# A gated cross-attention block on Trainium2: q's stack transfers issued from ScalarE's queue

## The chip, the cores and the metric

The kernel runs on one core of a Trainium2 chip. The metric is the device time of one execution in microseconds. It is written in Bass, with one instruction stream for each engine (TensorE, VectorE, ScalarE, GpSimd, SyncE), which meet only through semaphores.

## The reference

For 32 batch rows of 256 tokens and 512 features, the kernel computes a gated cross-attention and a gated feed-forward block, both with a residual:

```python
x = x + tanh(g_xattn[0]) * xattn(layernorm(x), ctx_1024, ctx_1024, mask, Wq, Wk, Wv, Wo, bo)
x = x + tanh(g_ffn[0]) * ffn(layernorm(x), w_gate, w_up, w_down)

def xattn(Q, K, V, mask, ...):          # 16 heads of 32 features
    q, k = apply_rope(Q @ Wq.T), apply_rope(K @ Wk.T)
    v = V @ Wv.T
    scores = q k^T / sqrt(32), masked by mask and causally
    return (softmax(scores) @ v) @ Wo.T + bo

def ffn(x, wg, wu, wd):                  # hidden width 1536, weights are integers / 127
    return (silu(x @ wg.T) * (x @ wu.T)) @ wd.T
```

## The kernel before, in words

There are two phases. attention_phase goes through the 32 batch rows and writes each row's result to x2_scratch; ffn_phase reads it back. The change is in the attention phase alone.

Precision: every matmul operand is split into a rounded part (hi) and the rest (lo), and a product is three matmuls (hi hi, hi lo, lo hi). For the scores the three are done in one: q_stack and k_stack are tiles of 96 partitions, with three blocks of 32 features for each head: q has (hi, hi, lo), k has (hi, lo, hi). They are filled by DMA from SBUF to SBUF. The projected and rotated q lies in qt_hi and qt_lo, the same for k. stack_half(name, b, u) moves one half (u = 0 or 1, eight heads) of one of the two tensors for row b: six transfers of 128 KB, three blocks by two halves of a block (odd), all on SyncE's queue. It waits for rope_split (GpSimd has written both parts) and for scored (TensorE has read what the old contents were wanted for), and every transfer adds 16 to stacked, on which TensorE waits ahead of head 0 or head 8 of the row (score, L734 and L735).

Each engine's stream is written out by hand. In attention, body(b) has 16 steps s, one a head. In step s TensorE scores head s+1, transposes the probabilities of head s-2 (L750, into one bank probt_ps), multiplies with v every fourth step (L768, L772), and does a slice of a projection for another row: q of row b+1 in steps 0 to 3 (L674), v of b+1 in steps 4 to 7 (L704), o of b-1 in steps 8 to 11 (L704), k of b+2 in steps 12 to 15 (L674). L720 transposes the normalised x of b+2 in steps 12 and 14.

ScalarE in step s copies the transposed probabilities of head s-2 (L405; every fourth one is VectorE's), takes the exponentials of head s (L390, two and their sums), and in some steps rounds or copies a tile (L428 in steps 0, 4, 8, 12, L439 in steps 1, 5, 12, 14, L420 in 6 and 8, L412 in 13 and 15). TensorE can only transpose the next head when the copy of the last is out of probt_ps, and needs the exponentials of the head it transposes.

GpSimd goes through one long list a row: rope of k for b+1, first half (L321, L327, L329), split_out(b-1, 2) (L343), rope of k, second half, residual(b-1) (L337: adds the gated bias to x_res once the load of x_res has landed), rope of q, first half, split_out(b-1, 3), rope of q, second half, inverse_std and normalise of x for b+2 (L305, L312), split_ctx(b+2) (L299, writes ctx_lo), split_out(b, 0 and 1). Nothing in the list is passed over. project_along("o", b-1, ...) waits for out_split, which split_out(b-1, 3) completes; project_across("k", b+2, ...) waits for ctx_split, which split_ctx(b+2) completes.

SyncE's body(b) is also a list:

```python
stack_half("k", b, 1)
stack_half("q", b, 1)
load_x(b + 2)          # x_raw, 512 KB
load_ctx(b + 2)        # ctx_raw, 512 KB
load_residual(b + -1)  # x_res, 512 KB
stack_half("k", b + 1, 0)
stack_half("q", b + 1, 0)
load_mask(b + 2)
store_x2(b + -1)
```

The line numbers are those of the kernel before.

Of the kernel before, what the change touches and what calls it, by code (L numbers as in the profile page):

```python
# [8 lines left out]
F32 = mybir.dt.float32  # L9
# [8 lines left out]
H, DH = 16, 32  # L18
# [10 lines left out]
HALF_HEADS = H // 2  # L29
# [38 lines left out]
def each_batch(body):  # L68

    for row in range(B):  # L70
        body(Batch(row))


def attention_phase(nc, x, ctx_t, mask, g_xattn, wq_t, wk_t, wv_t, wo_t, bo, cos, sin, causal, ident, x2_dram):
# [4 lines left out]
    with ExitStack() as ctx:  # L79
        def sb(name, shape, dt=F32):  # L80
            return ctx.enter_context(nc.sbuf_tensor(name, shape, dt))
# [4 lines left out]
        def sem(name):  # L86
            return ctx.enter_context(nc.semaphore(name))
# [26 lines left out]
        t_hi = {n: sb(f"{n}t_hi", [P, KT, S], F32R) for n in "qk"}  # L114
        t_lo = {n: sb(f"{n}t_lo", [P, KT, S], F32R) for n in "qk"}
        stack = {n: sb(f"{n}_stack", [STACK, H, S], F32R) for n in "qk"}
# [51 lines left out]
        rope_split = {n: sem(f"{n}_rope_split") for n in "qk"}  # L168
        stacked = {n: [sem(f"{n}_stacked{u}") for u in range(2)] for n in "qk"}
        v_copied = sem("v_copied")  # L170

        scored = sem("scored")
# [31 lines left out]
        @block.sync  # L204
        def _(sp):
            for dst, src in ((identity, ident), (cos_sb, cos), (sin_sb, sin), (causal_sb, causal)):
                sp.dma_start(dst[:], src).then_inc(consts_loaded, 16)
            sp.dma_start(gate[:, :], g_xattn.to_broadcast([P, 1])).then_inc(consts_loaded, 16)
            sp.dma_start(gate_bo[:, :], bo.to_broadcast([P, D])).then_inc(consts_loaded, 16)

            def load_weight(n):
                if n >= 2:

                    sp.wait_ge(weight_split, n - 1)
                rows = list(weights.values())[n].rearrange("(k p) n -> p k n", p=P)
                sp.dma_start(w_stage[n % 2], rows).then_inc(weight_loaded[n], 16)

            def load_x(b):
                if b.exists:
                    tokens = x[b.row].rearrange("(t p) d -> p t d", p=P)  # L220

                    sp.wait_ge(xn_ready, b.count(TT, 0))
                    sp.dma_start(x_raw[:, :, :], tokens).then_inc(x_loaded, 16)

            def load_residual(b):
                if b.exists:
                    tokens = x[b.row].rearrange("(t p) d -> p t d", p=P)

                    sp.wait_ge(x2_stored, b.count(16, 0))
                    sp.dma_start(x_res[:, :, :], tokens).then_inc(res_loaded, 16)  # L230

            def load_ctx(b):
                if b.exists:
                    features = ctx_t[b.row].rearrange("(k p) s -> p k s", p=P)

                    sp.wait_ge(ctx_split, b.count(1, 0))
                    sp.dma_start(ctx_raw[:, :, :], features).then_inc(ctx_loaded, 16)

            def load_mask(b):
                if b.exists:  # L240
                    keys = mask[b.row:b.row + 1, :].to_broadcast([P, S])

                    sp.wait_ge(pad_ready, b.count(1, 0))
                    sp.dma_start(mask_int[:, :], keys).then_inc(mask_loaded, 16)

            def stack_half(name, b, u):

                if b.exists:

                    sp.wait_ge(rope_split[name], b.count(2, u + 1))  # L250

                    sp.wait_ge(scored, (b + -1).count(H, 8 * u + 8))
                    parts = {"q": (t_hi["q"], t_hi["q"], t_lo["q"]), "k": (t_hi["k"], t_lo["k"], t_hi["k"])}[name]
                    for block_no, src in enumerate(parts):
                        for odd in range(2):
                            row = block_no * DH + odd * DH // 2
                            sp.dma_start(stack[name][row:row + DH // 2, HALF_HEADS * u:HALF_HEADS * (u + 1), :].bitcast(F32),
                                         src[:, 2 * u + odd, :].bitcast(F32)).then_inc(stacked[name][u], 16)

            def store_x2(b):  # L260
                if b.exists:
                    tokens = x2_dram[b.row].rearrange("(t p) d -> p t d", p=P)
                    sp.wait_ge(x2_ready, b.count(TT, TT))
                    sp.dma_start(tokens, x_res[:, :, :]).then_inc(x2_stored, 16)

            def body(b):
                stack_half("k", b, 1)
                stack_half("q", b, 1)
                load_x(b + 2)
                load_ctx(b + 2)  # L270
                load_residual(b + -1)
                stack_half("k", b + 1, 0)
                stack_half("q", b + 1, 0)
                load_mask(b + 2)
                store_x2(b + -1)

            load_weight(0)
            load_weight(1)
            load_x(Batch(0))
            load_ctx(Batch(0))  # L280
            load_mask(Batch(0))
            load_weight(2)
            load_weight(3)
            body(Batch(-1))
            each_batch(body)
            body(Batch(B))
            sp.wait_ge(x2_stored, 16 * B)

# [82 lines left out]
        def _(act):  # L371
# [8 lines left out]
            def exponentials(b, h):  # L380
                if not b.exists:
                    return
                g, q = divmod(h, HG)

                if q == 0:

                    act.wait_ge(rcp_done, b.count(HG, g - 1))
                act.wait_ge(masked, b.count(H, h + 1))
                for t, (lo, hi) in enumerate(((0, P), (P, 3 * P))):
                    last = nc.scalar.activation(prob[:, h % 4, lo:hi], prob[:, h % 4, lo:hi], ACT.Exp,  # L390
                                                bias=neg_max[:, h % 4, t:t + 1], scale=-1.0,
                                                accum_out=row_sum[:, g % 2, t, q:q + 1])
                last.then_inc(exp_done, 1)

            def copy_probt(b, h):
                if not b.exists or dve_copies(h):
                    return

                if b.is_first:

                    act.wait_ge(weight_split, 4)

                act.wait_ge(pv_done, b.count(HG, h // HG - 1))
                act.wait_ge(prob_transposed, b.count(H, h + 1))
                nc.scalar.activation(probt[:, h % 8, :], probt_ps[:, 0:3 * P], ACT.Copy).then_inc(probt_copied_act, 1)  # L405
# [9 lines left out]
            def copy_v(b, t):  # L415
                if b.exists:

                    act.wait_ge(pv_done, b.count(HG, -HG))
                    act.wait_ge(projected["v"], b.count(TT, t + 1))
                    nc.scalar.activation(v_sb[:, b.c, t, :], proj_ps[t][:, :], ACT.Copy).then_inc(v_copied, 1)  # L420

            def copy_rcp(b, g):
                if not b.exists:
                    return

                act.wait_ge(out_scaled, b.count(KT, g))
                act.wait_ge(pv_done, b.count(HG, g + 1))
                nc.scalar.activation(rcp_across[:, :], out_ps[g % 2][:, S:2 * S], ACT.Copy).then_inc(rcp_copied, 1)  # L428

            def round_out(b, g):  # L430
                if not b.exists:
                    return

                if g < 2:
                    act.wait_ge(out_half_read, b.count(1, 0))
                else:
                    act.wait_ge(projected["o"], b.count(TT, 0))
                act.wait_ge(out_scaled, b.count(KT, g + 1))
                nc.scalar.activation(ot_hi[:, g, :], out_sb[:, g % 2, :], ACT.Copy).then_inc(out_rounded, 1)  # L439

            def body(b):
                for s in range(H):
                    copy_probt(*b.head(s - 2))
                    if s % HG == 0:
                        copy_rcp(*b.group(s // HG - 2))
                    exponentials(b, s)
                    if s in (6, 8):
                        copy_v(b + 1, (s - 6) // 2)
                    if s in (13, 15):
                        round_x(b + 2, (s - 13) // 2)  # L450
                    if s in (1, 5):
                        round_out(b + -1, 2 + s // 4)
                    if s in (12, 14):
                        round_out(b, (s - 12) // 2)

# [783 lines left out]
```

## Time and profile before

| | us |
|---|---|
| median of 3 runs | 2594.0 (2593.01 to 2596.64) |
| the profiled execution | 2592.9 |
| its span, first to last instruction | 2591.1 |
| attention phase, about | 0 to 1425 |
| TensorE busy | 2381.0 (92%) |
| VectorE busy | 1474.6 (57%) |
| ScalarE busy | 1133.8 (44%) |
| GpSimd busy | 873.5 (34%) |

Busy shares are averages over two stages with different loads: GpSimd works in attention alone. TensorE's busy time is modelled from the starts of pipelined matmuls. Register, semaphore and DMA-issuing instructions aren't counted as busy. A batch row of attention takes some 42 us. The rows below are from one row of the steady part, from 604 to 656 us, unless they say otherwise; step 0 of that row begins on TensorE at 615.18.

### The profile page before, as it was taken

The page shows a single profiled execution, that of the slowest core. Times are in us where ns is not written, and L with a number is a line of the kernel's source. Part 1 is how long each engine was busy: PE and PEld are TensorE (multiplying, and loading weights), DVE is VectorE, ACT ScalarE, POOL GpSimd, SP SyncE. Part 2 cuts the span into 40 slices and gives each one's busy share as a digit, 9 for nine tenths or more (in the row PEclk, how much of TensorE's full clock was granted, in tenths as well). Part 3 has the DMA queues.
Part 4 walks back from the last instruction along what each step waited for, and adds up shares of the span by engine and source line. Part 5 has one row for each costly group of instructions (what it writes and reads, how often), then busy time and mean ns, then how long its engine had stood idle before and what let it go on. Part 6 is the DMA issues. An engine that isn't in the chain of part 4 may idle for free. (4 is left out here: it accounts for less than half of the span.)

```text
span 2591.1 us, 51224 instructions
## 1 busy us (share of the span) xinstructions
PE 2381.0 (92%) x17786; PEld 2126.0 (82%) x17786; DVE 1474.6 (57%) x4769; ACT 1133.8 (44%) x3691; POOL 873.5 (34%) x838
## 2 busy tenths in 40 slices
PE   3989889998989898988996899999999999999999
PEld 3777777787878787777774789999999999999998
DVE  3656566666566665656563745555555555555554
ACT  1556555555555565656564622222222222222222
POOL 5566665656565666666561000000000000000000
PEclk9999999999999999999997899999999999999999
DMA  6778787777877787878783400000000000010000
GB/s 152 114 119 139 122 139 120 134 135 117 135 117 141 121 139 115 140 119 138 120 121 70 162 34 33 21 29 34 34 33 34 33 18 34 33 34 34 33 28 22
DMA packets 180867, 223.52 MB, mean 86 GB/s; under 512 B 16512, under 2 KB 135808, under 8 KB 180608
## 3 DMA queue, kind: packets, MB, share of 16 engines
q1 hardware_dynamic: 180608, 220.20, 45.8%
q8 instruction: 146, 2.39, 0.4%
q14 instruction: 113, 0.93, 0.2%
HBM read 85.92 MB, written 33.55 MB: 46 GB/s over the span
## 5 line engine op out<-in xcount | busy, mean ns | idle before, releaser
L1129 PE MATMUL gu_ps<-ffn_xt_hi,ffn_hi 128*128 128x256 f32 x3072 | 500.1, 285 | 8.2 <-issue 4.8
L1129 PE MATMUL gu_ps<-ffn_xt_lo,ffn_hi 128*128 128x256 f32 x3072 | 493.1, 283 | 0.0
L390 ACT ACTIVATE prob<-prob,neg_max 128x128 f32<-128x128 f32 (+1 forms) x1024 | 454.6, 448 | 87.5 <-DVE neg_max L547 85.1
L945 ACT ACTIVATE th<-gu_ps 128x256 f32<-128x256 f32 x384 | 148.0, 385 | 765.6 <-PE gu_ps L1129 765.6
L1129 PEld LDWEIGHTS gu_ps<-ffn_xt_hi,ffn_hi 128*128 128x128 f32 x3072 | 444.2, 191 | 38.9 <-issue 9.2
L1039 DVE SCALAR_TENSOR_TENSOR silu<-th,gu_ps 128x256 f32<-128x256 f32 x384 | 161.7, 421 | 493.2 <-ACT th L945 493.2
L1129 PEld LDWEIGHTS gu_ps<-ffn_xt_lo,ffn_hi 128*128 128x128 f32 x3072 | 423.8, 191 | 0.0
L405 ACT ACTIVATE probt<-probt_ps 128x384 f32<-128x384 f32 x384 | 188.8, 492 | 465.0 <-PE probt_ps L750 463.1
L925 POOL TENSOR_TENSOR ffn_rstd<-ffn_var_eps,ffn_minus_half 128x2 f32<-128x2 f32 x32 | 22.7, 709 | 1093.9 <-DVE ffn_var_eps L1021 1093.9
L547 DVE CUSTOM_DVE_ANT_0 prob<-score_ps,mask_sb 128x128 f32<-128x128 f32 (+1 forms) x1024 | 319.5, 349 | 23.4 <-PE score_ps L735 21.9
L1141 PE MATMUL down_ps<-ffn_hi,hid_lo 128*128 128x512 f32 x768 | 304.7, 397 | 0.0
L1141 PE MATMUL down_ps<-ffn_hi,hid_hi 128*128 128x512 f32 x768 | 302.4, 394 | 0.4 <-DVE hid_lo L1052 0.4
L750 PE MATMUL probt_ps<-identity,prob 128*128 128x128 f32 x1536 | 268.2, 285 | 4.5 <-ACT probt L405 2.9
L321 POOL TENSOR_TENSOR rope_sum<-rope_sum,rope_sin 128x256 f32<-128x256 f32 x256 | 203.7, 816 | 117.3 <-DVE rope_sin L500 117.3
L390 ACT ACTIVATION_READ_ACCUMULATOR prob<-prob,neg_max 128x1 f32 x1024 | 194.9, 190 | 0.0
L674 PE MATMUL proj_ps<-ctx_hi,wk_hi 128*128 128x256 f32 x512 | 157.8, 308 | 38.9 <-issue 38.9
L582 DVE TENSOR_TENSOR out_sb<-out_ps,rcp_across 128x256 f32<-128x256 f32 x128 | 54.3, 424 | 230.2 <-ACT rcp_across L428 230.2
L343 POOL TENSOR_TENSOR ot_lo<-out_sb,ot_hi 128x256 fp32r<-128x256 f32 x128 | 93.9, 733 | 242.4 <-ACT ot_hi L439 241.7
L750 PEld LDWEIGHTS probt_ps<-identity,prob 128*128 128x128 f32 x1536 | 163.3, 144 | 6.4 <-ACT probt L405 4.0
L704 PE MATMUL proj_ps<-wo_hi,ot_hi 128*128 128x512 f32 x256 | 117.3, 458 | 51.8 <-issue 51.8
L1052 DVE TENSOR_TENSOR hid_lo<-hid,hid_hi 128x256 fp32r<-128x256 f32 x384 | 162.9, 424 | 1.5 <-ACT hid_hi L950 0.6
L674 PE MATMUL proj_ps<-xnt_hi,wq_hi 128*128 128x256 f32 x512 | 153.8, 300 | 9.7 <-DVE rope_sin L500 9.7
(103 smaller groups left out, 5186.3 us busy)
## 6 DMA issues: line engine op xcount, KB each, us to landing
k_stack<-kt_hi SPq DMA_DIRECT2D x256, 128.0 KB, 4.6
q_stack<-qt_hi SPq DMA_DIRECT2D x256, 128.0 KB, 5.5
x_raw<-in_x SPq DMA_DIRECT2D x32, 512.0 KB, 8.6
ctx_raw<-in_ctx_t SPq DMA_DIRECT2D x32, 512.0 KB, 9.5
k_stack<-kt_lo SPq DMA_DIRECT2D x128, 128.0 KB, 4.7
q_stack<-qt_lo SPq DMA_DIRECT2D x128, 128.0 KB, 6.2
x_res<-in_x SPq DMA_DIRECT2D x32, 512.0 KB, 10.2
x_scratch<-x_res SPq DMA_DIRECT2D x32, 512.0 KB, 2.8
```

Source lines behind the costliest of these rows:

```text
L321: last = nc.gpsimd.tensor_tensor(rope_sum[:, u, odd, :], rope_sum[:, u, odd, :], rope_sin[:, u, 1 - odd, :], ALU.add)
L390: last = nc.scalar.activation(prob[:, h % 4, lo:hi], prob[:, h % 4, lo:hi], ACT.Exp, bias=neg_max[:, h % 4, t:t + 1], scale=-1.0, accum_ou ...
L405: nc.scalar.activation(probt[:, h % 8, :], probt_ps[:, 0:3 * P], ACT.Copy).then_inc(probt_copied_act, 1)
L547: last = nc.vector.tensor_tensor_reduce(out=prob[:, n, lo:hi], in0=score_ps[h % 2][:, lo:hi], in1=mask_sb[:, b.c, lo:hi], scale=-SCALE, sc ...
L674: last = nc.tensor.matmul(proj_ps[u][:, tile * S:(tile + 1) * S], wt[:, k, cols], mv[:, k, :], start=(i == 0), stop=(i == len(steps) - 1))
L704: last = nc.tensor.matmul(proj_ps[t][:, :], st[:, k, t * P:(t + 1) * P], mv[:, k, :], start=(i == 0), stop=(i == n - 1))
L750: last = nc.tensor.transpose(probt_ps[:, k * P:(k + 1) * P], prob[:, h % 4, k * P:(k + 1) * P], identity[:, :])
L945: nc.scalar.activation(th[:, k % 2, :], gu_ps[k % 3][:, 0:S], ACT.Tanh, scale=0.5 * DEQ).then_inc(tanh_done, 1)
L1039: nc.vector.scalar_tensor_tensor(silu2[:, k % 2, :], th[:, k % 2, :], 1.0, gu_ps[k % 3][:, 0:S], ALU.add, ALU.mult).then_inc(silu_done, 1)
L1052: nc.vector.tensor_tensor(hid_lo[:, k % 3, :], hid[:, k % 2, :], hid_hi[:, k % 3, :].bitcast(F32), ALU.subtract).then_inc(hid_split, 1)
L1129: last = nc.tensor.matmul(gu_ps[k % 3][:, w * S:(w + 1) * S], weights[:, k, w, i * P:(i + 1) * P], xt[:, b.c, i, :], start=(n == 0), stop= ...
L1141: last = nc.tensor.matmul(down_ps[b.c][t][:, :], hid_part[:, k % 3, t * P:(t + 1) * P], weights[:, k, WD, :], start=(k == 0 and n == 0), s ...
```

## The change

q's stack transfers are taken out of SyncE's list. stack_keys does for k what stack_half did. stack_queries(b, u, block_no) is new in ScalarE's stream: it waits for the same two semaphores and issues the two transfers of one block. It is called in steps 0, 1 and 2 for the second half of row b, and in steps 9, 10 and 11 for the first half of row b+1, after the exponentials and roundings of the step. The transfers themselves, their sources, targets, sizes and semaphores are the same.

```diff
@@ SyncE
-            def stack_half(name, b, u):
+            def stack_keys(b, u):
                 if b.exists:
-                    sp.wait_ge(rope_split[name], b.count(2, u + 1))
+                    sp.wait_ge(rope_split["k"], b.count(2, u + 1))
                     sp.wait_ge(scored, (b + -1).count(H, 8 * u + 8))
-                    parts = {"q": (t_hi["q"], t_hi["q"], t_lo["q"]), "k": (t_hi["k"], t_lo["k"], t_hi["k"])}[name]
-                    for block_no, src in enumerate(parts):
+                    for block_no, src in enumerate((t_hi["k"], t_lo["k"], t_hi["k"])):
...
             def body(b):
-                stack_half("k", b, 1)
-                stack_half("q", b, 1)
+                stack_keys(b, 1)
                 load_x(b + 2)
                 load_ctx(b + 2)
                 load_residual(b + -1)
-                stack_half("k", b + 1, 0)
-                stack_half("q", b + 1, 0)
+                stack_keys(b + 1, 0)
                 load_mask(b + 2)
                 store_x2(b + -1)
@@ ScalarE
+            def stack_queries(b, u, block_no):
+
+                if b.exists:
+
+                    act.wait_ge(rope_split["q"], b.count(2, u + 1))
+
+                    act.wait_ge(scored, (b + -1).count(H, 8 * u + 8))
+                    src = (t_hi["q"], t_hi["q"], t_lo["q"])[block_no]
+                    for odd in range(2):
+                        row = block_no * DH + odd * DH // 2
+                        nc.scalar.dma_start(stack["q"][row:row + DH // 2, HALF_HEADS * u:HALF_HEADS * (u + 1), :].bitcast(F32),
+                                            src[:, 2 * u + odd, :].bitcast(F32)).then_inc(stacked["q"][u], 16)
+
             def body(b):
                 for s in range(H):
...
                     if s in (1, 5):
                         round_out(b + -1, 2 + s // 4)
+                    if s < 3:
+                        stack_queries(b, 1, s)
+                    if s in (9, 10, 11):
+                        stack_queries(b + 1, 0, s - 9)
                     if s in (12, 14):
                         round_out(b, (s - 12) // 2)
```

## Rows read from the trace of the kernel before

**Rows 1.** Windows, steady attention: busy us (instructions) by engine, clock, DMA share, GB/s.

```profile
120.00:1350.00 1230.00, 1108.16 (x8854) 953.51 (x8852) 764.46 (x2949) 718.48 (x2569) 768.95 (x730) 0.98 0.78 128
```

**Rows 2.** Waits of TensorE, 60 to 1425 us: total us, times, longest.

```profile
PE proj_ps L704 <- issue: 51.8, 30, 2.4
PE proj_ps L674 <- issue: 38.9, 31, 1.7
...
PE probt_ps L750 <- ACT probt L405: 2.9, 6, 0.6
```

**Rows 3.** Timeline, TensorE, one batch row: start, us, engine, line, operation, idle before.

```profile
624.81 0.51 PE L750 MATMUL probt_ps<-identity,prob 128*128 128x128 f32 x3
...
630.39 0.28 PE L734 MATMUL score_ps<-k_stack,q_stack 96*128 96x256 f32 x1
...
633.86 0.51 PE L750 MATMUL probt_ps<-identity,prob 128*128 128x128 f32 x3
636.23 0.48 PE L704 MATMUL proj_ps<-wo_hi,ot_hi 128*128 128x512 f32 x1 [1.86 <-issue]
...
647.62 0.36 PE L674 MATMUL proj_ps<-ctx_hi,wk_hi 128*128 128x256 f32 x1 [1.71 <-issue]
```

**Rows 4.** Timeline, GpSimd, the same batch row.

```profile
623.26 1.29 POOL L329 TENSOR_TENSOR kt_lo<-rope_sum,kt_hi 128x512 fp32r<-128x512 f32 x1
629.42 2.39 POOL L337 TENSOR_TENSOR x_res<-x_res,gate_bo 128x1024 f32<-128x1024 f32 x1 [4.87 <-DMA x_res<-in_x]
...
635.40 0.73 POOL L343 TENSOR_TENSOR ot_lo<-out_sb,ot_hi 128x256 fp32r<-128x256 f32 x1
...
645.18 2.35 POOL L299 TENSOR_TENSOR ctx_lo<-ctx_raw,ctx_hi 128x1024 fp32r<-128x1024 f32 x1
```

**Rows 5.** Waits of GpSimd, 60 to 1425 us.

```profile
POOL x_res L337 <- DMA x_res<-in_x: 143.5, 31, 7.5
```

**Rows 6.** Timeline, SyncE's DMA queue, the same batch row.

```profile
609.78 1.20 SPq L257 DMA_DIRECT2D k_stack<-kt_hi  x2
...
613.91 2.65 SPq L257 DMA_DIRECT2D q_stack<-qt_hi  x4
...
619.11 0.53 SPq L230 DMA_DIRECT2D x_res<-in_x  x1
...
635.47 2.48 SPq L257 DMA_DIRECT2D q_stack<-qt_hi  x4
```

**Rows 7.** Windows of 2 us, the same batch row.

```profile
616.00:618.00 2.00, 1.81 (x16) 1.84 (x17) 1.76 (x10) 1.68 (x6) 1.74 (x3) 1.00 1.17 127
...
624.00:626.00 2.00, 2.00 (x16) 1.87 (x16) 0.00 (x0) 0.58 (x2) 0.55 (x1) 1.00 1.06 346
```

**Rows 8.** DMA issues of 609.7-610.3, 613.1-613.9, 617.2-617.9, 619.1-619.6: count, KB, us to landing.

```profile
k_stack<-kt_hi SPq DMA_DIRECT2D x1, 128.0 KB, 3.3
...
k_stack<-kt_hi SPq DMA_DIRECT2D x2, 128.0 KB, 5.3
...
q_stack<-qt_lo SPq DMA_DIRECT2D x2, 128.0 KB, 7.6
...
x_res<-in_x SPq DMA_DIRECT2D x1, 512.0 KB, 10.2
```

**Rows 9.** Timeline, ScalarE, the same batch row.

```profile
617.49 0.19 ACT L390 ACTIVATION_READ_ACCUMULATOR prob<-prob,neg_max 128x1 f32 x1
618.45 0.49 ACT L405 ACTIVATE probt<-probt_ps 128x384 f32<-128x384 f32 x1 [0.77 <-PE probt_ps L750]
...
620.03 0.39 ACT L390 ACTIVATE prob<-prob,neg_max 128x128 f32<-128x128 f32 x1
...
622.33 0.49 ACT L405 ACTIVATE probt<-probt_ps 128x384 f32<-128x384 f32 x1 [1.33 <-PE probt_ps L750]
...
638.49 0.49 ACT L405 ACTIVATE probt<-probt_ps 128x384 f32<-128x384 f32 x1 [1.91 <-PE probt_ps L750]
```

**Rows 10.** Line L257, 120 to 1350 us: duration ns min/median/max of one issue.

```profile
L257 SPq DMA_DIRECT2D q_stack<-qt_hi x232: 547/604/1948, 130.8 to 1333.9; - x116
```

More of the change, by code:

```diff
@@ L244, in load_mask @@
                     sp.dma_start(mask_int[:, :], keys).then_inc(mask_loaded, 16)
-            def stack_half(name, b, u):
+            def stack_keys(b, u):
                 if b.exists:
-                    sp.wait_ge(rope_split[name], b.count(2, u + 1))
+                    sp.wait_ge(rope_split["k"], b.count(2, u + 1))
                     sp.wait_ge(scored, (b + -1).count(H, 8 * u + 8))
-                    parts = {"q": (t_hi["q"], t_hi["q"], t_lo["q"]), "k": (t_hi["k"], t_lo["k"], t_hi["k"])}[name]
-                    for block_no, src in enumerate(parts):
+                    for block_no, src in enumerate((t_hi["k"], t_lo["k"], t_hi["k"])):
                         for odd in range(2):
                             row = block_no * DH + odd * DH // 2
-                            sp.dma_start(stack[name][row:row + DH // 2, HALF_HEADS * u:HALF_HEADS * (u + 1), :].bitcast(F32),
-                                         src[:, 2 * u + odd, :].bitcast(F32)).then_inc(stacked[name][u], 16)
+                            sp.dma_start(stack["k"][row:row + DH // 2, HALF_HEADS * u:HALF_HEADS * (u + 1), :].bitcast(F32),
+                                         src[:, 2 * u + odd, :].bitcast(F32)).then_inc(stacked["k"][u], 16)
             def store_x2(b):
```

## The prediction, made before the change was run

> **What bounds the kernel now.** I first cut the span into its stages. Attention runs to about 1425 us and its steady part has TensorE 90% busy, ScalarE 58%, and the DMA engines at 0.78 of their time [rows 1]. The rest is the feed-forward phase; the change doesn't touch it. So the question is what TensorE waits for in the other tenth of attention. Its waits over all 32 rows [rows 2] put 51.8 us ahead of L704 (o's projection, once a batch row) and 38.9 us ahead of L674 (nearly all ahead of k's projection), both with the releaser "issue", which names nobody. ScalarE's probability copies cost it only 2.9 us in all.
>
> To find who ends the two unnamed waits I put one batch row of TensorE [rows 3] beside the same stretch of GpSimd [rows 4]. TensorE is through the transposes of step 8 at about 634.3 and starts o's projection only at 636.23. The code says it needs out_split; GpSimd's ot_lo ends at 635.40 + 0.73 = 636.13. k's projection starts at 647.62; GpSimd's ctx_lo ends at 645.18 + 2.35 = 647.53. So both waits are for GpSimd. From 629.42 on GpSimd works without a pause up to ctx_lo. Ahead of 629.42 it stands still: k's kt_lo is done at 624.55, and the residual addition waits for the load of x_res, 4.87 us here, 143.5 us in 31 rows [rows 4, 5]. So 51.8 / 30 = 1.7 us and 38.9 / 31 = 1.26 us a row on TensorE hang on the landing of x_res.
>
> Why is x_res late? SyncE's queue [rows 6]: six k transfers from 609.78, six q transfers from 613.91, x_raw, ctx_raw, and x_res at 619.11. It lands 10.2 us later, 629.3. And the DMA engines are full in between: their share is over 1 both while stacks move (127 GB/s) and while loads move (346 GB/s) [rows 7]. The landings give a ledger [rows 8]: the last k transfer (issued at 613.2) lands at 613.2 + 5.3 = 618.5, the last q transfer at 617.2 + 7.6 = 624.8, x_res at 629.3. Six q transfers take 6.3 us, 1.05 each; the three loads 4.5 us, 1.5 each.
>
> **The change part by part.**
>
> *Removed from SyncE.* Twelve issues a row. Six of them stand ahead of x_res, so its load is issued 6 x 0.604 = 3.6 us earlier [rows 10], at 615.5. Issuing earlier alone is worth nothing, as the engines are full; what counts is what stands ahead of x_res: with q behind it, it would land at 618.5 + 4.5 = 623.0; with all of q still ahead, at 629.3.
>
> *Where q's bytes go.* ScalarE's step 0 ends its exponentials at 617.49 + 0.19 = 617.7 [rows 9] and then issues the first pair. From issue to first byte a lone transfer takes 3.3 - 1.05 = 2.2 us [rows 8], so pair 1 reaches the DMA engines at 619.9, when about 1.4 us of the 4.5 us of loads are done. The two queues must share the engines. Pair 2 is issued after step 1, from about 620.6, so its bytes come at 622.8; pair 3 is issued from 622.9, so at 625.1. Ends: only pair 1 gets in ahead, x_res lands at 625.1; pairs 1 and 2 both do, 627.2; all three, 629.3. I take pair 1 and most of pair 2, 626.9, that is 2.4 us earlier, since pair 2 arrives with x_res well under way.
>
> *What 2.4 us is worth.* GpSimd's chain from the residual to ctx_lo moves up by 2.4 us; it is free at 624.55, and in this row it waits for nothing else between 629.42 and ctx_lo; VectorE's inputs to rope and to the normalisation could only bind it if it moved up by much more. The wait at L704 goes whole (1.7 us), TensorE comes to k's projection 1.7 us sooner, and of that wait 1.26 - (2.4 - 1.7) = 0.56 us stays. Gain 2.4 us a row, 30 rows: 72 us. Ends: 4.2 us or more (first pair only) takes all of it, 2.96 us a row, 51.8 + 38.9 = 91 us; 0 us if all of q still goes first.
>
> *Added to ScalarE.* Two issues in each of six steps of sixteen, 7.3 us a row by SyncE's price of 604 ns each (547 to 1948) [rows 10]; no row shows an issue on ScalarE. Its nearest bounds are zero (hidden while ScalarE's last exponential runs) and 1.95 us; I take 0.61, SyncE's median for the same transfer. Behind the issues wait the probability copy of the next step, which lets TensorE transpose the next head, and the exponentials. Step by step, steps 0 to 3: step 0 ends at 617.7, issues to 618.9; step 1 (copy, exponentials, rounding: 1.6 us, as from 618.45 to 620.03) to 620.5, issues to 621.7; step 2 (exponentials alone, 0.88) to 622.6, issues to 623.8; step 3's copy then ends at 624.3 instead of 622.8 [rows 9]. TensorE asks for it at 624.81 [rows 3], in step 4. 0.5 us of slack are left, and step 4 ScalarE has caught up. In steps 9 to 11 the same sum runs from 638.49: 1.3 us of copy and exponentials, 1.2 of issues, 0.9 of exponentials, 1.2 of issues and the copy's 0.5 end at 643.6. TensorE asks for that copy some 1.1 us before it comes to k's projection, which is at 647.62 - 1.71 = 645.9, so at 644.8; with the wait at L704 gone both sides of this move up together. So the cost on the path is nil at 0.61; with the jitter of issues I put 0.1 us a row, 4 us with startup and the last rows.
>
> *The waits that move.* rope_split of q's first half is met at 635.4 (SyncE's q issue at 635.47 [rows 6]), 3.5 us before ScalarE asks in step 9, at 638 or later; the second half and scored are met long before. So ScalarE issues without standing. The first half's last pair is issued by 644 and lands by 648; it is read some 3 us and more after that. The second half's last pair is the tight one: issued by 623.8, and the engines have worked off everything by 629.3; score(8) reads it at 630.39 [rows 3]. 1.1 us of margin.
>
> *Sum.* The profiled execution took 2592.9 us (span 2591.1). 2592.9 - 72 + 4 = 2525. The median of the runs is 2594.0, 1.1 above: 2526.
>
> A rule of the Trainium skill speaks against this. "DMA: Bandwidth & Descriptors", Issuing engines are not separate DMA queues, says that transfers from several engines run on the same 16 DMA engines and interleave, so that a second issuing engine saves only issue time. The trace agrees that the engines are shared and full here [rows 7]. By that rule alone the 3.6 us of earlier issue would be hidden behind the same bytes, and the sum would be about 2593; my sum rests on the order of the bytes, not on more bandwidth.
>
> **Rivals.**
>
> *The bytes don't change places* (2594, range 2585 to 2602). If q's packets are served so readily that x_res still comes last, it lands at 629.3 and both waits stay. For: full DMA engines, and pair 1 and 2 come before the loads are through. Against: the loads have 1.4 us alone, and pair 3 reaches the engines after 625.
>
> *q's second half comes late* (about 2552). If loads push q back or ScalarE's issues take 0.8 us, the last pair lands 1 us after 630.39, and each row loses 1.0 us ahead of score(8): gain 1.4 a row, 42 us. Against: 1.1 us of margin.
>
> *ScalarE becomes the bound* (slower, about 2670). The copy of step 3 ends at 620.5 + 6 issues + 0.2 for the semaphores; it must be there at 624.81, so TensorE starts to wait at 0.68 us an issue. At 1.2 us, which single rows of SyncE exceed, it waits 6 x 0.52 = 3.1 us after steps 0 to 2 and some 1.9 us after 9 to 11: 5.0 - 2.4 = 2.6 us a row lost, 78 us. The break-even is at about 1.0 us an issue. For: ScalarE does more than SyncE, and the order behind it is strict. Against: nothing in an issue depends on who sends it, and SyncE's median is 0.604.
>
> **How the numbers follow.** Forecast 0.68 (own range 2500 to 2545). Late q 0.08. Bytes in the same order 0.12: 0.03 of it faster, 0.07 same, 0.02 slower. ScalarE the bound 0.12, all slower. A measurement of this kernel tells about 0.2%, 5 us, from no change. Faster 0.79, same 0.07, slower 0.14. Range 2500 (all 91 us, and 3 more) to 2602, which takes in the second and first rivals and leaves out the third and the tail of the first.
>
> **What would show it.** x_res landing 2 to 4 us earlier relative to the last k issue; GpSimd's wait for it down from 4.7 us to under 2.5; the wait ahead of L704 gone and that ahead of L674 about halved. ScalarE's issues near 0.6 us each; waits of TensorE for ScalarE's copy still of a few us in all. I am wrong if the waits of L750 for ScalarE's copy or of L734 for q_stack grow to tens of us, or if GpSimd's wait for x_res stays at 4.7 us.

## The result, and the profile after

The changed kernel takes 2495.5 us (median of 4 runs, 2494.21 to 2497.36) against 2594.8 for the kernel before; the ratio is 0.9618, 95% interval 0.9601 to 0.9635. That is 99 us faster; 68 were forecast, and the time lies 4.5 us under the range. In the profiled executions the span fell from 2591.1 to 2495.6, by 95.5 us. A batch row of attention went from 42.2 to 38.9 us (mean of 28 rows, from one k projection to the next), by 3.3 us.

The page of the changed kernel: span, TensorE's line, and the DMA queues (packets, MB, share of 16 engines). q10 is ScalarE's queue, which the kernel before didn't have.

```profile
span 2495.6 us, 51352 instructions
...
PE 2355.0 (94%) x17786; PEld 2111.2 (85%) x17786; DVE 1440.3 (58%) x4769; ACT 1133.4 (45%) x3691; POOL 876.7 (35%) x838
...
q1 hardware_dynamic: 125312, 169.85, 30.0%
q10 hardware_dynamic: 55296, 50.36, 14.5%
```

The waits of TensorE in attention (total us, times, longest). L688 is k's projection, L718 o's and L764 the transposes, which were L674, L704 and L750 [rows 2]:

```profile
PE proj_ps L688 <- issue: 20.6, 31, 1.7
...
PE probt_ps L764 <- ACT probt L402: 2.8, 6, 0.6
PE proj_ps L718 <- issue: 2.4, 1, 2.4
```

The wait ahead of o's projection is gone but for one time, 51.8 to 2.4 us. The one ahead of k's projection fell from 38.9 to 20.6. Together 67.7 us. Waits for ScalarE's copies are as they were, 2.8 us.

GpSimd's waits, where [rows 5] had 143.5 us for x_res:

```profile
POOL rstd L302 <- DVE var_eps L505: 34.7, 28, 4.4
...
POOL x_res L334 <- DMA x_res<-in_x: 9.4, 11, 2.7
```

and its timeline in one batch row (the row's first k issue is at 649.48), to be laid beside [rows 4]:

```profile
663.69 1.29 POOL L326 TENSOR_TENSOR kt_lo<-rope_sum,kt_hi 128x512 fp32r<-128x512 f32 x1
664.94 2.40 POOL L334 TENSOR_TENSOR x_res<-x_res,gate_bo 128x1024 f32<-128x1024 f32 x1
...
676.43 1.22 POOL L302 TENSOR_TENSOR rstd<-var_eps,minus_half 128x2 f32<-128x2 f32 x1 [1.24 <-DVE var_eps L505]
...
681.94 2.38 POOL L296 TENSOR_TENSOR ctx_lo<-ctx_raw,ctx_hi 128x1024 fp32r<-128x1024 f32 x1
```

The residual addition now starts as k's kt_lo ends, without a wait. Further down is a wait that the kernel before hardly had: 1.24 us for VectorE's var_eps, ahead of rstd. ctx_lo ends at 684.32, and k's projection starts at 684.42.

SyncE's queue in the same row, and the landing of x_res:

```profile
649.48 1.20 SPq L256 DMA_DIRECT2D k_stack<-kt_hi  x2
...
654.48 0.51 SPq L230 DMA_DIRECT2D x_res<-in_x  x1
```

```profile
x_res<-in_x SPq DMA_DIRECT2D x1, 512.0 KB, 10.2
```

x_res lands at 654.48 + 10.2 = 664.7, 15.2 us after the first k issue; in the kernel before it was 629.3 - 609.8 = 19.5 [rows 6, 8]. The forecast had 17.1. Over all rows of the steady part the medians are 15.1 and 20.0. What the DMA engines moved in between (windows of 2 us: busy us and instructions of TensorE, its weight loads, VectorE, ScalarE and GpSimd, then clock, DMA share and GB/s; stacks alone moved 127 and loads alone 346 in [rows 7]):

```profile
658.00:660.00 2.00, 2.00 (x20) 2.00 (x19) 2.00 (x11) 1.22 (x5) 1.81 (x2) 1.00 1.09 363
660.00:662.00 2.00, 2.00 (x20) 2.00 (x19) 1.22 (x5) 1.42 (x7) 1.48 (x3) 1.00 1.09 330
662.00:664.00 2.00, 2.00 (x28) 1.46 (x27) 1.89 (x10) 1.24 (x5) 1.79 (x4) 1.00 1.15 132
```

q's first pair was issued from 657.26, so its bytes could have been served from 659.5 on. Still the rate stays that of loads until 662. By queue, the traffic from 657.3 to 661.2, and then from 661.5 to 663.2:

```profile
q1 hardware_dynamic: 977, 1.41, 105.2%
```

```profile
q10 hardware_dynamic: 272, 0.25, 113.2%
...
q1 hardware_dynamic: 4, 0.01, 2.2%
```

Up to 661.2 not one packet of q had moved: the three loads went almost whole ahead of it. Only the last four packets of x_res moved among q's. Its landing, 15.2 us after the first k issue, is what the forecast had for one pair ahead of it (625.1 - 609.8 = 15.3), but no pair went ahead.

ScalarE, same row, steps 0 and 1 (ACTq rows are its DMA issues), and the price of one issue there, to go with [rows 9, 10]:

```profile
657.10 0.41 ACT L387 ACTIVATE prob<-prob,neg_max 128x128 f32<-128x128 f32 x1
657.26 0.55 ACTq L448 DMA_DIRECT2D q_stack<-qt_hi  x1
...
657.50 0.50 ACT L387 ACTIVATE prob<-prob,neg_max 128x256 f32<-128x256 f32 x1
657.85 0.62 ACTq L448 DMA_DIRECT2D q_stack<-qt_hi  x1
...
658.87 0.49 ACT L402 ACTIVATE probt<-probt_ps 128x384 f32<-128x384 f32 x1 [0.78 <-PE probt_ps L764]
```

```profile
L448 ACTq DMA_DIRECT2D q_stack<-qt_hi x228: 554/568/908, 131.8 to 1223.8; - x114
```

An issue takes 0.57 us in ScalarE's stream and starts while the exponentials ahead of it still run. The next copy, at 658.87, waits for TensorE anyway.

### The profile page after: what moved, and what is told of

It is laid out like the page before. It is cut to its first block and busy times, and to the rows that moved or that the text cites. A ratio compares the mean times of both kernels' runs of the same rounds, so it can differ in the third digit from the quotient of the medians.

```text
span 2495.6 us, 51352 instructions
## 1 busy us (share of the span) xinstructions
PE 2355.0 (94%) x17786; PEld 2111.2 (85%) x17786; DVE 1440.3 (58%) x4769; ACT 1133.4 (45%) x3691; POOL 876.7 (35%) x838
## 5 line engine op out<-in xcount | busy, mean ns | idle before, releaser
L1143 PEld LDWEIGHTS gu_ps<-ffn_xt_hi,ffn_hi 128*128 128x128 f32 x3072 | 444.3, 191 | 38.9 <-issue 9.2
L764 PE MATMUL probt_ps<-identity,prob 128*128 128x128 f32 x1536 | 264.8, 282 | 4.5 <-ACT probt L402 2.8
L318 POOL TENSOR_TENSOR rope_sum<-rope_sum,rope_sin 128x256 f32<-128x256 f32 x256 | 193.8, 777 | 117.7 <-DVE rope_sin L514 117.7
L688 PE MATMUL proj_ps<-ctx_hi,wk_hi 128*128 128x256 f32 x512 | 156.8, 306 | 20.6 <-issue 20.6
L764 PEld LDWEIGHTS probt_ps<-identity,prob 128*128 128x128 f32 x1536 | 161.4, 142 | 6.3 <-ACT probt L402 4.0
L688 PE MATMUL proj_ps<-xnt_hi,wq_hi 128*128 128x256 f32 x512 | 153.9, 301 | 9.7 <-DVE rope_sin L514 9.7
L1155 PEld LDWEIGHTS down_ps<-ffn_hi,hid_hi 128*128 128x128 f32 x768 | 146.1, 190 | 17.0 <-DVE hid_lo L1066 1.0
```

The lines of the kernel that those rows point to most:

```text
L318: last = nc.gpsimd.tensor_tensor(rope_sum[:, u, odd, :], rope_sum[:, u, odd, :], rope_sin[:, u, 1 - odd, :], ALU.add)
L688: last = nc.tensor.matmul(proj_ps[u][:, tile * S:(tile + 1) * S], wt[:, k, cols], mv[:, k, :], start=(i == 0), stop=(i == len(steps) - 1))
L764: last = nc.tensor.transpose(probt_ps[:, k * P:(k + 1) * P], prob[:, h % 4, k * P:(k + 1) * P], identity[:, :])
L1143: last = nc.tensor.matmul(gu_ps[k % 3][:, w * S:(w + 1) * S], weights[:, k, w, i * P:(i + 1) * P], xt[:, b.c, i, :], start=(n == 0), stop= ...
L1155: last = nc.tensor.matmul(down_ps[b.c][t][:, :], hid_part[:, k % 3, t * P:(t + 1) * P], weights[:, k, WD, :], start=(k == 0 and n == 0), s ...
```

## The experiments

All ratios are to the kernel before, and were measured together with it. Its own median was 2594.8 us with the changed kernel, 2589.1 with the first, second, third and fifth runs and 2593.8 with the others, so runs of different sets are compared by their ratios.

**One. The order alone, without ScalarE.** In the kernel before, the load of x_res goes ahead of q's second half:

```diff
             def body(b):
                 stack_half("k", b, 1)
+                load_residual(b + -1)
                 stack_half("q", b, 1)
                 load_x(b + 2)
                 load_ctx(b + 2)
-                load_residual(b + -1)
```

> The kernel before (all of q's transfers on SyncE's queue, none on ScalarE's), with one call moved: the load of x_res goes ahead of q's second half in SyncE's list. Theory 1 (the gain comes from x_res landing before GpSimd asks for it, not from ScalarE's queue): x_res lands near 10 us after the first k issue instead of 19.5, GpSimd doesn't wait for it, and the time is that of the changed kernel, 2495, within 8 us. Rival (two queues carry more, or SyncE's freed issue time is what counts): the time stays at 2595 or gets back less than half of the 99 us.

2492.7 us, ratio 0.9623 (0.9607 to 0.9639), against 0.9618 for the changed kernel. The waits of TensorE and GpSimd:

```profile
PE proj_ps L674 <- issue: 18.3, 31, 1.7
```

```profile
POOL rstd L305 <- DVE var_eps L491: 40.4, 30, 4.4
...
POOL x_res L337 <- DMA x_res<-in_x: 2.9, 1, 2.9
```

Moving one line in SyncE's list gives the whole gain with nearly the same waits left over. x_res lands still earlier, 10.4 us after the first k issue in one row (issued at 651.74, landed by 658.28, first k issue at 647.91), and that brings nothing more. So ScalarE's queue as such brings nothing that can be told from noise. What the change does for the time is that it takes q's second half out from in front of x_res. The Trainium skill's rule that was set against the change, in "DMA: Bandwidth & Descriptors", Issuing engines are not separate DMA queues, says that a second issuing engine saves issue time only; this run agrees with it as far as the queue goes (0.9623 without the second queue, 0.9618 with it).

**Two and three. The order undone, with q left on ScalarE.** In the changed kernel:

```diff
             def load_residual(b):
                 if b.exists:
+                    if (b + 1).exists:
+                        sp.wait_ge(scored, (b + 1).count(H, 6))
```

The third run has 5 for 6.

> The changed kernel, with SyncE waiting for the score of the row's head 5 (scored, 6 heads) ahead of the load of x_res, so that it lands about 20 us after the first k issue, as in the kernel before; q stays on ScalarE's queue. Theory 1: the whole gain goes, 2590 to 2610, with GpSimd's wait for x_res back at about 5 us a row, the wait ahead of o's projection back, and TensorE's spells at the lower clock back too (12 in the kernel before, one in the changed kernel, in the steady part). Rival (x_res is only one of several gains from the second queue): at most half goes, under 2545.

> As the run before, but held only till the score of head 4 (scored, 5 heads), some 3 us sooner, so x_res lands 16.5 to 18 us after the first k issue: 2 to 3 us behind GpSimd. Theory 1: GpSimd waits 2 to 3 us a row, 1 us or less of it reaches TensorE after the slack that var_eps leaves, 2500 to 2550. Rival (the second queue itself): 2495.

With 6: 2579.6 us, ratio 0.9954 (0.9937 to 0.9971). With 5: 2573.6, ratio 0.9930 (0.9913 to 0.9946). So of the 3.8% that the change gained, 3.4 and 3.1 are lost again. TensorE's and GpSimd's waits with 6 (here L720 is o's projection, L690 k's):

```profile
PE proj_ps L690 <- issue: 47.8, 30, 1.7
PE proj_ps L720 <- issue: 47.1, 31, 2.8
```

```profile
POOL x_res L336 <- DMA x_res<-in_x: 136.2, 31, 6.8
```

The two waits are back, 94.9 us in all against 90.7 in the kernel before, and so is GpSimd's, 136.2 against 143.5. What stands behind x_res in SyncE's list isn't held up: the next k issue comes 19.9 us after the first one in both (669.81 here, 669.33 in the changed kernel). With 5 I had expected x_res to land 1.5 to 3 us sooner. It didn't:

```profile
645.99 1.20 SPq L258 DMA_DIRECT2D k_stack<-kt_hi  x2
...
658.88 0.37 SPq L232 DMA_DIRECT2D x_res<-in_x  x1
```

```profile
x_res<-in_x SPq DMA_DIRECT2D x1, 512.0 KB, 6.4
```

It was issued at 658.88, after q's six transfers had been issued on the other queue (the last of them landed at 664.2), and landed at 665.3, 19.3 us after the first k issue. With 6 it was issued 3.1 us later in the row (665.92, the first k issue at 649.95), when q was nearly through, and GpSimd could start on it at 669.54, 19.6 us after. So this load, issued behind q, landed behind q although the two were on different queues. In the changed kernel x_res is issued 2.8 us ahead of q's first pair, and nearly all its bytes go first. As a test of a smaller delay the third run failed, since it gave nearly the same delay twice; as a test of what sets the landing it is the clearest row of the study.

The second run stayed under the 2590 to 2610 expected for it, the third came out over its 2500 to 2550. Part of the gain that both kept is clock, which comes next.

**Four. Does TensorE's idling cost clock?** The parts so far don't add up: 67.7 us of waits had gone, and 95.5 us of span. In the kernel before, the granted clock (third column from the end) fell to half for 3.4 us at a time. One such spell, windows of 2 us:

```profile
602.00:604.00 2.00, 0.66 (x5) 0.41 (x4) 0.97 (x2) 1.84 (x7) 2.00 (x1) 1.00 0.00 0
604.00:606.00 2.00, 1.63 (x11) 1.66 (x12) 0.78 (x6) 0.10 (x1) 0.97 (x2) 0.85 0.49 185
606.00:608.00 2.00, 2.00 (x11) 2.00 (x11) 0.00 (x0) 0.50 (x2) 0.00 (x0) 0.50 0.21 77
608.00:610.00 2.00, 2.00 (x15) 1.79 (x13) 0.62 (x2) 1.35 (x5) 0.00 (x0) 0.80 0.00 0
```

k's projection starts at 604.37 after its wait; the clock is down, at 1.2 of 2.4 GHz, from about 605.4 to 608.8. In windows of 2 us from 120 to 1240 us there are 11 such spells in the kernel before, costing 18.8 us (the sum of 2 us times one minus the clock), 1 in the changed kernel (1.7 us), none in the first run, and 4 and 5 in the second and third (6.8 and 8.5 us). Against the kernel before, the second run so spent 12.0 us less on the lower clock and 4.2 more on the two waits, out of 10.9 us less span; the third 10.3 less on the clock, with the waits the same, out of 17.1. The rest of both, 3 and 7 us, isn't explained. Three of the 11 follow a wait ahead of k's projection, eight one ahead of o's. After those eight, TensorE comes late to k's projection and finds little to wait for. Two waits of such a row of the kernel before, with a spell from about 510 to 513 between them:

```profile
508.55 0.48 PE L704 MATMUL proj_ps<-wo_hi,ot_hi 128*128 128x512 f32 x1 [1.86 <-issue]
...
519.88 0.36 PE L674 MATMUL proj_ps<-ctx_hi,wk_hi 128*128 128x256 f32 x1 [0.24 <-issue]
```

In rows without a spell the second is 1.71. In the second and third runs spells followed waits printed at 1.71 to 1.86. To see whether the waits bring them, the fourth run leaves the waits of the kernel before and gives TensorE something to do in them:

```diff
+            def fill(tile):
+                for i in range(8):
+                    nc.tensor.matmul(tile[:, 0:S], w_hi["q"][:, 0, 0:P], w_hi["k"][:, 0, 0:S], start=True, stop=True)
...
                         pe.wait_ge(weight_split, 4)
-                        pe.wait_ge(out_split, b.count(KT, KT))

                         if (b + 2).exists:
                             pe.wait_ge(v_copied, (b + 2).count(TT, t + 1))
+                            if t == 0:
+                                fill(proj_ps[t])
                         else:
                             pe.wait_ge(x2_ready, (b + -1).count(TT, t + 1))
+                        pe.wait_ge(out_split, b.count(KT, KT))
```

and the same ahead of ctx_split for k's first half.

> The kernel before, with eight extra matmuls of 256 columns on TensorE in each of the two waits (ahead of o's and ahead of k's projection), into the projection's own bank ahead of its first real matmul, so they change no result and end before out_split and ctx_split come (8 x 0.12 = 1.0 us in waits of 2 us). Theory 2 (the waits also cost time through the granted clock, which falls to half for about 3.4 us after some of k's waits, 11 times in the steady part): with TensorE working in part of the waits the spells get fewer, 0 to 4, and the time falls by 10 to 18 us, ratio 0.993 to 0.996, although there is more work. Rival (the spells have nothing to do with the waits): as many spells, ratio 1.000 or above.

2586.6 us (10 runs, against 13 of the kernel before at 2593.8), ratio 0.9973 (0.9963 to 0.9982). No spell is left from 120 to 1240 us, and GpSimd still waits 138.8 us for x_res. What is left of the two waits, which the trace now names, and the clock at the same place of the row:

```profile
PE proj_ps L680 <- POOL ctx_lo L299: 23.7, 31, 1.3
PE proj_ps L712 <- POOL ot_lo L343: 21.4, 27, 2.9
```

```profile
602.00:604.00 2.00, 1.26 (x11) 1.06 (x11) 1.53 (x5) 1.53 (x7) 2.00 (x2) 1.00 0.00 0
604.00:606.00 2.00, 2.00 (x19) 2.00 (x19) 0.21 (x3) 0.00 (x0) 0.41 (x1) 1.00 0.69 262
```

More work, and 7 us less time. So the spells come of the idle time in the waits (of o's more often than of k's, which alone the expectation named), and the clock is a term of its own. It brought less than the 10 to 18 us expected. The two waits of the row at 508 us say why: GpSimd sets the time at which k's projection can start, so a spell ahead of it only shortens the wait there. Eight of the 11 spells are mostly paid out of the next wait (1.71 - 0.24 = 1.5 of their 1.7 us each). 3 x 1.7 + 8 x 0.2 = 6.7 us are left on the path, against 7 measured.

**Five and six. How much can ScalarE's stream hide?** All six issues in one step, then four in one and two in the next:

```diff
-                    if s < 3:
-                        stack_queries(b, 1, s)
-                    if s in (9, 10, 11):
-                        stack_queries(b + 1, 0, s - 9)
+                    if s == 0:
+                        for block_no in range(3):
+                            stack_queries(b, 1, block_no)
+                    if s == 9:
+                        for block_no in range(3):
+                            stack_queries(b + 1, 0, block_no)
```

> The changed kernel, with the six transfers of each half of q issued in one step (steps 0 and 9) instead of two in each of three steps. Theory A (issues take ScalarE's stream in order, 0.6 us each, hidden only as far as exponentials already dispatched still run): six take 3.6 us, the next probability copy comes 2 us late, TensorE waits for it 1.2 us, twice a row: 2560 to 2575. Theory B (ScalarE's issues run beside its work): 2495, within 5 us.

The second of the two:

```diff
+                    if s == 0:
+                        stack_queries(b, 1, 0)
+                        stack_queries(b, 1, 1)
+                    if s == 1:
+                        stack_queries(b, 1, 2)
...
```

> The changed kernel, with q's issues four in one step and two in the next (steps 0 and 1, 9 and 10), between the changed kernel's two in each of three and the run that had six in one, which cost 1.6 us a row. Working: four issues end 2.4 us after they start at step 0's exponentials, the next copy is 0.8 us late and is done just as TensorE asks for it. Theory A with that slack: 2495 to 2503. Rival (every issue beyond two costs its 0.6 us): half of the block's loss, 2515 to 2525.

Six in one: 2546.0 us, ratio 0.9824 (0.9807 to 0.9841), 2.1% or 53 us above the changed kernel, and less than the 2560 to 2575 expected. Four and two: 2504.5, ratio 0.9657 (0.9638 to 0.9675), 0.4% or 10 us above, a little more than the 2495 to 2503 expected from the slack. The waits of TensorE for ScalarE's copy, first with six, then with four:

```profile
PE probt_ps L766 <- ACT probt L402: 50.2, 38, 2.2
```

```profile
PE probt_ps L770 <- ACT probt L402: 7.4, 14, 1.4
```

and ScalarE's step 0 with six:

```profile
641.49 0.56 ACTq L448 DMA_DIRECT2D q_stack<-qt_hi  x1
...
642.08 0.62 ACTq L448 DMA_DIRECT2D q_stack<-qt_hi  x1
...
642.79 1.26 ACTq L448 DMA_DIRECT2D q_stack<-qt_hi  x2
644.15 1.21 ACTq L448 DMA_DIRECT2D q_stack<-qt_lo  x2
645.47 0.49 ACT L402 ACTIVATE probt<-probt_ps 128x384 f32<-128x384 f32 x1 [3.15 <-PE score_ps L751]
```

Issues do block: the next copy stands behind them until 645.47, 2.5 us after TensorE's transposes for it (642.49 + 0.51), and TensorE then waits 1.41 us at its next transposes. It costs 1.6 us a row and not twice that: in the row looked at, the block of step 9 leaves TensorE no wait. So the prediction was right to put the copies behind the issues, and the change's two issues a step are hidden. At what price an issue would stop being hidden (0.68 us in the prediction) no run measured.

**Seven and eight. What is left ahead of k's projection?** In the changed kernel GpSimd waits for var_eps. VectorE's variance(b + 2) moves one step up:

```diff
                     if s in (6, 7):
                         statistics(b + 2, s - 6)
+                    if s == 7:
+                        variance(b + 2)
...
-                    if s == 8:
-                        variance(b + 2)
```

> The changed kernel, with VectorE's variance(b+2) moved from step 8 (behind scale_out, which waits for ScalarE's copy) to the end of step 7. In the changed kernel GpSimd waits 1.2 us a row for var_eps, and TensorE still waits 0.66 us a row (20.6 us) ahead of k's projection. Theory 1 (with x_res early, var_eps is what GpSimd's chain to ctx_lo hangs on): GpSimd's wait for var_eps goes, TensorE's wait ahead of k's projection falls under 5 us, and the time falls by 15 to 22 us, ratio to the kernel before 0.953 to 0.956. Rival (that wait hangs on the length of GpSimd's own work): same as the changed kernel, 0.962.

The eighth run has the same edit in the first run's kernel.

> The kernel before with the load of x_res ahead of q's second half on SyncE's queue and variance(b+2) in step 7; nothing on ScalarE's queue. Theory 1: as the run before, 0.953 to 0.956. Rival: statistics wait for x_raw, which lands last in this order, and var_eps gains nothing: 0.962.

On the changed kernel: 2469.3 us, ratio 0.9522 (0.9502 to 0.9542). On the first run's kernel, with nothing on ScalarE's queue: 2464.5, ratio 0.9500 (0.9482 to 0.9519). GpSimd's waits with the changed kernel's queues:

```profile
POOL x_res L334 <- DMA x_res<-in_x: 11.9, 12, 3.7
...
POOL rstd L302 <- DVE var_eps L505: 1.9, 1, 1.9
```

Its wait for var_eps is down from 34.7 to 1.9 us, and so is TensorE's wait ahead of k's projection, from 20.6:

```profile
PE proj_ps L688 <- issue: 4.1, 4, 1.7
```

1.0% or 25 us fell, where 15 to 22 were expected; 16.5 us of it is the wait, the rest isn't explained. In the eighth run 1.2% fell, to under the 0.953 to 0.956 expected. It is the fastest kernel of the study, 129 us under the kernel before, and it leaves q where it was. It was also 5 us faster than the seventh, measured in the same set; as the two differ in order and in queue, no run says which of them that is.

## Why the prediction was wrong

*What bounds the kernel.* Right. Both unnamed waits were for GpSimd, and GpSimd's were for x_res: making x_res early by order alone took 3.8% away, making it late again by a hold brought 3.4% back.

*Removed from SyncE: the order counts, not the issue time.* Right, by the first and third runs.

*Where q's bytes go.* This is the first step that failed: the term "2.4 us earlier" was too small. I let pair 1 and most of pair 2 in ahead of x_res. It came 19.5 - 15.2 = 4.3 us earlier in the row shown (4.9 by the medians), since no packet of q moved before 661.2. That 4.3 is close to the near end (4.2, pair 1 ahead) is luck: no pair was ahead, and the last packets of x_res were late among q's.

*What that is worth.* This is the second step that failed. I made the row 2.4 us shorter, and it got 3.3 us shorter, not 4.3, as var_eps became the limit. And "Ends: 4.2 us or more takes all of it, 2.96 us a row, 91 us" took the idle time that the trace prints for TensorE as the most there was to gain; 3.3 us is more than that, with k's wait not even gone. Three things in it were off:
- The clock. Spells at half clock followed some of the waits, 18.8 us before and 1.7 after: 17 us, in no term of the sum. Some 12 of the 17 are wait that a spell had swallowed (8 x 1.5 us, missing from the printed 38.9); only the rest, about 5 us, is what the clock itself gave back.
- The printed idle is short of the wait. At 624.81 the transposes are followed by the projection after 0.27 us, at 633.86 after 2.37 [rows 3]; the wait is worth 2.10 us, and the row prints 1.86, since the matmuls' modelled ends reach into it. 0.24 us in 30 rows are 7 us.
- VectorE's inputs "could only bind it if it moved up by much more". At 4.3 us var_eps did bind it, and kept 20.6 us ahead of k's projection. With x_res earlier than forecast and this limit, the two printed waits lost 67.7 us, close to the 72 forecast for them by chance.

So 67.7 + 17 + 7 = 92 of the 95.5 us of span; 3.5 us aren't placed. The fourth run shows that the spells come of the waits, and the seventh that var_eps was the limit. The 92 is a sum over one trace of each kernel (the spells counted from 120 to 1240 us, the waits over all of attention); no single run isolates its parts.

Of the 31 us between 2526 and 2495.5, by the forecast's own sum, 19 come of the landing (all 91 us in place of 72), 4 of the cost on ScalarE's side that wasn't there, and 8 lie beyond what it took for the ceiling.

*Added to ScalarE.* Right: 0.57 us an issue for my 0.61, waits of TensorE for the copy 2.8 us after and 2.9 before. I let the issues begin when the exponentials had ended; they began while these still ran. The 4 us of cost for jitter weren't there.

*The rivals.* The bytes did change places. q's second half came in time: no wait for q_stack is among the longest of the changed kernel. ScalarE didn't become the bound, but the fifth run shows that it would have at six issues a step. None of the rivals was on the fast side. The low end of the range stood 3 us beyond "all 91 us", as if idle time were a ceiling, and that is why the time fell outside.

## What to carry to other kernels

Before moving transfers to another engine's queue, look at what stands behind them in their own: here one load, wanted by an engine that others wait for, stood behind six transfers that weren't urgent, and moving that one line gave all of the gain. When a wait of TensorE goes, count the start-to-start distance and not the printed idle, and look at the granted clock after such waits: a slow stretch can hide a part of the next wait, as it did here for 12 us. Then ask which input is late next (var_eps here) and move that too.

## What the runs showed of the hardware that I had not expected

Two DMA queues on full engines didn't share them evenly: the loads issued first went on at 330 to 363 GB/s with q's transfers already issued on the other queue, and a load issued 1.2 us after the last of q's landed 1.1 us after it. The granted clock fell to half (1.2 GHz) after waits printed at 1.71 to 1.87 us, in 11 of some 26 batch rows, and not after every such wait; eight short matmuls in each wait kept it at 2.4 GHz from 120 to 1240 us. ScalarE's DMA issue starts while the exponentials ahead of it run, and two a step cost nothing that could be told from noise (0.9618 against 0.9623 without them); four and two cost 0.4%, six 2.1%.
